# Two reorderings in an eight-core gated state-space and mixture-of-experts kernel: the statistics of x, and the lag of TensorE's sums

## The chip, the cores and the metric

The kernel runs on all 8 cores of one Trainium2 chip, one launch, no exchange between cores. The metric is the device time of the slowest core, in microseconds.

## The reference, cut to what matters

```python
for y in (0, 1):                         # two layers
    x = x + tanh(g_xattn[y]) * ssm_y(ctx, z=layernorm(x))
    x = x + tanh(g_ffn[y])   * moe_y(layernorm(x))

def ssm(hidden, z):                      # hidden 256 x 128, d_inner 256, 16 states
    u = silu(conv4(in_proj(hidden)))     # depends on ctx alone
    dt_lo, B, C = split(x_proj(u))
    delta = softplus(dt_proj(dt_lo) + b)
    # scan over the 256 positions, for each of 16 states n:
    #   s = s * exp(delta * A[n]) + delta * u * B[n];   y += s * C[n]
    return (y + D * u) * silu(z)         # only z depends on x
```

x is 4 x 256 x 256, ctx 4 x 256 x 128. Layer 0's experts are 14 of 176 wide with a shared one of 352, layer 1's are 16 of 128 with a shared one of 256; two experts are taken for each token. Everything is float32.

## The kernel before

Two cores share a sequence of 256 tokens. Both compute the whole of layer 0, each its own 128 tokens at the end of layer 1. The order of the work on every engine is written out by hand: a prologue for each engine, then one list of steps made by `order()`, which every engine walks, taking the steps that have a part for it. An engine works its queue in order, and semaphores tie the engines together.

The prologue makes u, delta and du (= delta * u) of layer 0. PE multiplies ctx with the input weights. ACT starts the four taps of the convolution (`first_tap`, L842), DVE adds the other three for each of two halves of the channels (`conv`, L1262). ACT takes tanh, `silu_conv` (L1269) gives u. PE's `proj` and `dt` give B, C and the raw time step. B and C are cut into three bf16 pieces for PE: ACT makes the high one, POOL the rest of it (`less_high`, L620), DVE the cast of that (`split_b(0, 1)`, L1278), POOL the last (`less_mid`, L625). The softplus is `dt_exp` on ACT (L866), `softplus_start` on DVE (L1286 and L614), `softplus_part` (L1296), a logarithm on ACT between two loads of its table (L871, L889, L891), and the sum on DVE (L1304). DVE also takes the mean and variance of x for the first norm: two `stats` (a memset to `pause` and BATCH_NORM_STATS2, L1330), two `moments` (a memset, the aggregate L1336 and the addition of epsilon L1338). POOL turns these into 1/std much later, and `factors` and ACT's `z_norm` use them in units 2 and 4 of the scan.

The scan of layer 0 has 8 units g of two states each. A unit goes through five places:

- `brep g`, `crep g` on PE (L1059): B and C of two states copied to all partitions, B into bank ps_b or ps_x in turn, C into ps_out1. `brep g` waits until the product of unit g-2 has left the bank; `crep g` waits for ACT's copy of C of unit g-1.
- `decay g` on ACT (L917): exp(delta * A).
- `bmul g` on DVE (L1628): du * B into one of 5 `state` buffers; from unit 5 on it waits for the sum of unit g-5, which frees the buffer. Then `scan g` on DVE (L1641).
- `cmul g` on POOL (L645): state * C, with ACT's copy of C (`ccopy`, L816).
- `sum g` on PE (`add_up`, L1087): matmuls against the identity add the unit into ps_out0. The first one also adds D * u (L1070), two matmuls.

In the loop over g the steps stand as ccopy g, decay g+1, bmul g+1, scan g, brep g+2, cmul g, crep g+1, sum g-1. PE's queue around the first sums thus reads brep 3, crep 2, sum 0, brep 4, crep 3, sum 1, brep 5, crep 4, sum 2. Behind the scan come `late`, `gate`, the second norm and layer 0's experts, whose matmuls (L1172, L1213) take PE from 54 to 118 us of the span; the scan of layer 1 runs on DVE, ACT and POOL beside them. Layer 1's experts (L1187, L1229) end the kernel.

SP issues the loads in the order of need: conv_w0, x, conv_w1, ctx of layer 1, the packs, then the experts' weights. The ctx of layer 0 goes over ACT's queue.

Of the kernel before, what the change touches and what calls it, by code (L numbers as in the profile page):

```python
# [30 lines left out]
NH = D // P  # L31
# [5 lines left out]
NQ = NS // 2  # L37
# [13 lines left out]
Z_NORM, X_NORM, NORMS = (0, 4), (2, 6), 7  # L51
# [98 lines left out]
def order():  # L150

    o = []

    o.extend([("brep", 0), ("brep", 1), ("crep", 0), ("decay", 0), ("prep", 1), ("bmul", 0)])
    for g in range(NQ):
        o.append(("ccopy", g))
        if g + 1 < NQ:
            o.extend([("decay", g + 1), ("bmul", g + 1)])
        if g in LATE_AT and LATE_AT[g] != "dt":
            o.append((LATE_AT[g], 1))  # L160
        o.append(("scan", g))
        if g == GATE_UNIT:
            o.append(("factors", 0))
        if g + 2 < NQ:
            o.append(("brep", g + 2))
        if LATE_AT.get(g) == "dt":
            o.append(("dt", 1))
        o.append(("cmul", g))
        if g + 1 < NQ:
            o.append(("crep", g + 1))  # L170
        if g >= 1:
            o.append(("sum", g - 1))
    o.extend([("late", 0), ("sum", NQ - 1)])
    o.extend([("gate", 0), ("rest", 1), ("turn_y", 0), ("renorm", 0), ("turn_x", 0), ("x_parts", 0)])
    o.append(("skip", 1))

# [107 lines left out]
def build(nc, x_in, ctx_in, conv_in, pack_in, wide_in, down_in, row_in, const_in, sel_in, expert_in, out):  # L284
    with ExitStack() as stack:
        def sb(name, shape, dt=F32, on=stack):
            return on.enter_context(nc.sbuf_tensor(name, shape, dt))
# [4 lines left out]
        def sem(name):  # L292
            return stack.enter_context(nc.semaphore(name))


        x = sb("x", [P, NH, D])
# [102 lines left out]
        x_s = sem("x_loaded")  # L399
# [113 lines left out]
        def conv_col(y, name):  # L513
            a, b = CONV[name]
            return conv_w[y][:, a:b]
# [12 lines left out]
        def flat(a):  # L528
            return a.rearrange("p a b -> p (a b)")

        def in_bank(y, h):
            return (ps_gu[0], ps_gu[1], ps_gu[2], ps_b)[2 * y + h]
# [73 lines left out]
        def halve_conv(eng, ops, y):  # L606

            eng.wait_ge(conv_s[y], 16)
            ops.tensor_scalar(flat(conv_half[:, y]), conv_col(y, "conv"), 0.5, None, ALU.mult).then_inc(conv_halved[y], 1)
# [6 lines left out]
        def less_high(eng, ops, y):  # L616

            eng.wait_ge(b_high, y + 1)
            eng.wait_ge(proj_copied, y + 1)
            ops.tensor_tensor(rest[2 * GRP:, y], rest[2 * GRP:, y], bstack[2 * GRP:, y], ALU.subtract).then_inc(b_rest, 1)  # L620

        def less_mid(eng, ops, y):

            eng.wait_ge(b_mid, y + 1)
            ops.tensor_tensor(bstack[3 * GRP:, y], rest[3 * GRP:, y], bstack[3 * GRP:, y],  # L625
                              ALU.subtract).then_inc(b_split, 1)
# [8 lines left out]
        def cmul(eng, ops, g, halves):  # L635
# [9 lines left out]
            return ops.tensor_tensor(states, states, c.broadcast_to([P, halves.stop - halves.start, 2, L]), ALU.mult)  # L645

        steps = order()
        block = stack.enter_context(nc.Block())

# [602 lines left out]
        def _(dve):  # L1252
            def conv(y):

                dve.wait_ge(conv_halved[y], 1)
                for n, k in enumerate(reversed(range(PAD))):
                    for h in range(NH):
                        if n == 0:
                            dve.wait_ge(tap_begun, NH * y + h + 1)
                        else:  # L1260
                            dve.wait_ge(tap_done[h], PAD * y + n)
                        nc.vector.scalar_tensor_tensor(out=xc[:, y, h], in0=in_bank(y, h)[:, k:k + L],  # L1262
                                                       scalar=conv_half[:, y, h, k:k + 1], in1=xc[:, y, h],
                                                       op0=ALU.mult, op1=ALU.add).then_inc(tap_done[h], 1)

            def silu_conv(y):
                for h in range(NH):
                    dve.wait_ge(conv_tanh, NH * y + h + 1)
                    nc.vector.scalar_tensor_tensor(out=u[:, y, h], in0=v_th[:, y, h * L:(h + 1) * L], scalar=1.0,  # L1269
                                                   in1=xc[:, y, h], op0=ALU.add, op1=ALU.mult).then_inc(u_ready, 1)  # L1270

            def split_b(y, part):

                if part == 0:
                    less_high(dve, nc.vector, y)
                elif part == 1:
                    dve.wait_ge(b_rest, y + 1)
                    nc.vector.tensor_copy(bstack[2 * GRP:, y], rest[2 * GRP:, y]).then_inc(b_mid, 1)  # L1278
                else:
                    less_mid(dve, nc.vector, y)  # L1280

            def softplus_start(y):

                w, q = sp_w[:, y], sp_q[:, y]
                dve.wait_ge(dt_exp, y + 1)
                nc.vector.tensor_scalar(q, w, 1.0, -1.0, ALU.add, ALU.add).then_inc(sp_round, 1)  # L1286
                if y == 0:
                    softplus_rest(dve, nc.vector, y)
# [34 lines left out]
            def hold():  # L1323

                nc.vector.memset(pause[:, holds[0]:holds[0] + 1], 0.0)
                holds[0] += 1

            def stats(n, src):
                hold()
                nc.vector.bn_stats(stat[:, n], src).then_inc(stat_done, 1)  # L1330
# [13 lines left out]
                return nc.vector.tensor_scalar(to, src, mv[:, n, 0:1], rstd[:, n:n + 1], ALU.subtract, ALU.mult)  # L1344

            halve_conv(dve, nc.vector, 0)
            conv(0)
            silu_conv(0)
            conv(1)
            dve.wait_ge(x_s, 16)  # L1350
            for t in range(NH):
                stats(Z_NORM[0] + t, x[:, t])
            for t in range(NH):
                moments(Z_NORM[0] + t)

            def a_negate(y):
                dve.wait_ge(a_exp, y + 1)
                nc.vector.tensor_scalar(a_neg[:, y], a_neg[:, y], -1.0, None, ALU.mult).then_inc(a_ready, 1)

            a_negate(0)  # L1360
            split_b(0, 1)
            softplus_start(0)
            softplus_part(0)
            silu_conv(1)
# [255 lines left out]
            for what, arg in steps:  # L1620
# [21 lines left out]
                elif what == "half_scan":  # L1642
                    g, h = arg
# [147 lines left out]
```

## Time and profile before

| | |
|---|---|
| median of 3 runs | 155.62 us (155.26 to 156.05) |
| the profiled execution | 155.36 us, span of its slowest core (core 4) 153.6 us |
| spans of the 8 cores | 151.8 to 153.6 us |
| PE, DVE, ACT, POOL busy | 88%, 80%, 58%, 61% of the span |
| mean granted clock of PE | 0.943 to 0.966 of full speed |

The span runs from a core's first instruction to its last; 1.76 us of the profiled execution's time lie outside it. A row of a timeline gives the start in us from the span's start, the duration, the engine, the line and the operation with its tiles; in square brackets stands how long the engine had sat idle before it and what ended that. All rows are of core 4 unless another is named.

### The profile page before, as it was taken

The page shows a single profiled execution, that of the slowest core. Times are in us where ns is not written, and L with a number is a line of the kernel's source. Part 1 is how long each engine was busy: PE and PEld are TensorE (multiplying, and loading weights), DVE is VectorE, ACT ScalarE, POOL GpSimd, SP SyncE. Part 2 cuts the span into 40 slices and gives each one's busy share as a digit, 9 for nine tenths or more (in the row PEclk, how much of TensorE's full clock was granted, in tenths as well). Part 3 has the DMA queues.
Part 4 walks back from the last instruction along what each step waited for, and adds up shares of the span by engine and source line. Part 5 has one row for each costly group of instructions (what it writes and reads, how often), then busy time and mean ns, then how long its engine had stood idle before and what let it go on. Part 6 is the DMA issues. An engine that isn't in the chain of part 4 may idle for free.

```text
span 153.6 us, 2389 instructions; the slowest of 8 cores (151.8 to 153.6 us)
## 1 busy us (share of the span) xinstructions
PE 134.6 (88%) x661; PEld 96.8 (63%) x663; DVE 123.5 (80%) x278; ACT 88.5 (58%) x202; POOL 93.9 (61%) x87
## 2 busy tenths in 40 slices
PE   6872967995768589989999999999999988999993
PEld 1541433352324289767788788888999634888892
DVE  0399999899999879899889889889855983769662
ACT  3258999579873022376766568396653321594540
POOL 4004166747775460068499998989899711099950
PEclk9997555599999999999999999999999999999999
DMA  4779999999600005999402202102012000000001
GB/s 129 150 252 364 309 252 280 341 318 348 230 5 0 0 0 180 246 287 368 154 2 68 52 22 68 48 20 68 23 50 68 0 0 2 0 0 4 2 0 34
DMA packets 7500, 18.23 MB, mean 119 GB/s; under 512 B 1088, under 2 KB 1856, under 8 KB 7488
## 3 DMA queue, kind: packets, MB, share of 16 engines
q1 hardware_dynamic: 7344, 17.96, 38.3%
q10 hardware_dynamic: 144, 0.13, 0.3%
q8 instruction: 5, 0.08, 0.2%
q14 instruction: 7, 0.06, 0.1%
HBM read 17.96 MB, written 0.13 MB: 118 GB/s over the span
## 4 chain that ended last, share of the span: by engine, by line
PE 58%; DVE 20%; ACT 7%; issue 7%; POOL 4%; DMA 2%; DVEq 0%; ACTq 0%; POOLq 0%
PE ps_gu L1172 20%; PE ps_out L1213 9%; PE ps_gu L1187 7%; PE ps_out L1087 5%; PE ps_out L1229 4%; DVE xc L1262 3%; DMA ctx_t<-ctx_in 2%; DVE state L1641 2%; PE ps_b L1187 2%; PE ps_b L1043 2%; ACT ps_decay L917 2%; POOL state L645 2%; POOL wide_hl L715 2%; PE ps_t L1247 1%; PE ps_gu L1019 1%
## 5 line engine op out<-in xcount | busy, mean ns | idle before, releaser
L1172 PE MATMUL ps_gu<-xn_next,wide_raw 128*128 128x256 f32 (+1 forms) x224 | 42.6, 338 | 0.5 <-ACT xn_next L816 0.5
L1172 PEld LDWEIGHTS ps_gu<-xn_next,wide_raw 128*128 128x128 f32 x224 | 35.0, 191 | 3.7 <-ACT xn_next L816 0.7
L995 ACT ACTIVATE th<-ps_gu 128x256 f32<-128x256 f32 x29 | 11.1, 383 | 26.8 <-PE ps_gu L1172 22.1
L715 POOL TENSOR_TENSOR wide_hl<-wide_raw,wide_hl 128x1024 fp32r<-128x1024 f32 x9 | 21.3, 2371 | 3.8 <-ACT wide_hl L816 3.0
L645 POOL TENSOR_TENSOR state<-state,c_now 128x1024 f32<-128x1024 f32 (+1 forms) x9 | 17.9, 1994 | 8.7 <-DVE state L1641 8.7
L1213 PE MATMUL ps_out<-down_w,hid 128*128 128x256 f32 x88 | 22.5, 384 | 0.1
L1653 DVE TENSOR_TENSOR_SCAN state<-ps_x,state 128x512 f32<-128x512 f32 x16 | 19.6, 1224 | 0.6
L1694 DVE SCALAR_TENSOR_TENSOR th<-th,ps_gu 128x256 f32<-128x256 f32 x29 | 12.1, 417 | 7.0 <-ACT th L995 6.7
L1213 PEld LDWEIGHTS ps_out<-down_w,hid 128*128 128x128 f32 x88 | 15.2, 190 | 2.2 <-issue 0.3
L1087 PE MATMUL ps_out<-state,const 128*128 128x512 f32 x24 | 13.3, 684 | 3.6 <-POOL state L645 3.6
L1641 DVE TENSOR_TENSOR_SCAN state<-ps_decay,state 128x1024 f32<-128x1024 f32 x7 | 16.0, 2283 | 0.0
L733 POOL TENSOR_TENSOR down_lo<-down_w,down_hi 128x512 fp32r<-128x512 f32 x9 | 11.4, 1295 | 6.9 <-DVE cw L1588 6.9
L902 ACT ACTIVATE ps_x<-delta,a_neg 128x255 f32<-128x255 f32 x32 | 13.9, 474 | 1.1 <-DVE state L1653 1.1
L723 POOL TENSOR_TENSOR hid<-hid,z_normed 128x256 f32<-128x256 f32 x17 | 12.3, 730 | 2.7 <-ACT z_normed L816 2.6
L917 ACT ACTIVATE ps_decay<-delta,a_neg 128x255 f32<-128x255 f32 x32 | 13.3, 470 | 1.0 <-DVE state L1641 0.9
L1648 DVE TENSOR_TENSOR state<-du,ps_b 128x512 f32<-128x512 f32 x16 | 10.8, 677 | 0.0
L1087 PEld LDWEIGHTS ps_out<-state,const 128*128 128x128 f32 x24 | 4.7, 214 | 8.9 <-POOL state L645 4.9
L816 ACT ACTIVATE wide_hl<-wide_raw 128x1024 fp32r<-128x1024 f32 x9 | 9.5, 1051 | 0.0
L776 POOL TENSOR_TENSOR acc<-acc,state 128x512 f32<-128x512 f32 x7 | 8.9, 1272 | 0.6
L1603 DVE TENSOR_TENSOR hid<-ps_gu,th 128x256 f32<-128x256 f32 x20 | 8.5, 424 | 0.7
L768 POOL TENSOR_TENSOR state<-state,c_now 128x512 f32<-128x512 f32 x7 | 8.9, 1271 | 0.0
L1059 PE MATMUL ps_b<-bstack,sel 128*128 128x256 bf16 x24 | 5.1, 299 | 3.8 <-POOL bstack L625 2.8
(208 smaller groups left out, 250.1 us busy)
## 6 DMA issues: line engine op xcount, KB each, us to landing
wide_raw<-wide_in SPq DMA_DIRECT2D x20, 512.0 KB, 11.4
down_w<-down_in SPq DMA_DIRECT2D x20, 256.0 KB, 13.5
expert<-expert_in SPq DMA_DIRECT2D x1, 704.0 KB, 13.7
pack<-pack_in SPq DMA_DIRECT2D x2, 273.0 KB, 7.3
conv_w<-conv_in SPq DMA_DIRECT2D x2, 133.0 KB, 3.9
x<-x_in SPq DMA_DIRECT2D x1, 256.0 KB, 3.5
ctx_t<-ctx_in ACTq DMA_DIRECT2D x1, 129.5 KB, 3.6
ctx_t<-ctx_in SPq DMA_DIRECT2D x1, 129.5 KB, 4.9
```

The source lines that it names most:

```text
L645: return ops.tensor_tensor(states, states, c.broadcast_to([P, halves.stop - halves.start, 2, L]), ALU.mult)
L715: nc.gpsimd.tensor_tensor(wide_hl[:, j, 0], wide_raw[:, j, 0], wide_hl[:, j, 1].bitcast(F32), ALU.subtract).then_inc(wide_lo_done, 1)
L723: nc.gpsimd.tensor_tensor(hid[:, i % HID_PLACES], hid[:, i % HID_PLACES], cw_now[:, n % 2], ALU.mult).then_inc(hid_by_pool, 1)
L902: ins = nc.scalar.activation(ps_x[:, i * L + 1:(i + 1) * L], delta[:, 1, h, 1:L], ACT.Exp, scale=a_neg[:, 1, n:n + 1])
L917: ins = nc.scalar.activation(ps_decay[g % 2][:, o + 1:o + L], delta[:, 0, h, 1:L], ACT.Exp, scale=a_neg[:, 0, n:n + 1])
L1087: mm = pe.matmul(ps_out[0][:], ident, unit(g)[:, :, i], start=False, stop=False)
L1172: mm = pe.matmul(gu_bank(arg)[:, out_cols], wide_raw[:, j, 1, first:first + P], xn_next[:, d, tokens], start=(d == 0), stop=(d == NH - 1))
L1187: mm = pe.matmul(gu_bank(arg)[:], xn, w, start=(i == 0), stop=(i == len(prods) - 1))
L1213: mm = pe.matmul(ps_out[tile][:, 0:D], hid[:, arg % HID_PLACES, at:at + P], down_w[:, j, blk * D:(blk + 1) * D], start=(j == blk == 0), st ...
L1641: nc.vector.tensor_tensor_scan(s, a[:], s, 0.0, ALU.mult, ALU.add).then_inc(scan_done, 1)
L1653: nc.vector.tensor_tensor_scan(s, ps_x[:], s, 0.0, ALU.mult, ALU.add).then_inc(scan_done, 1)
L1694: nc.vector.scalar_tensor_tensor(out=th[:, arg % HIDS], in0=th[:, arg % HIDS], scalar=1.0, in1=gu_bank(arg)[:, 0:PIECE], op0=ALU.add, op1= ...
```

## The change

The two `stats` of x move from behind `conv(1)` to ahead of `conv(0)`, with DVE's wait for the load of x (`x_s`). The `moments` stay behind the convolutions, and `split_b(0, 1)` moves from behind `a_negate(0)` to ahead of them. In `order()` the sum of a unit of layer 0 is put behind that of two units later instead of one: PE's queue becomes brep 3, crep 2, brep 4, crep 3, sum 0, brep 5, crep 4, sum 1, and so on, and the last sums are made up behind the loop. No instruction is added or removed.

```diff
--- before.py
+++ after.py
@@ -168,9 +168,9 @@
         o.append(("cmul", g))
         if g + 1 < NQ:
             o.append(("crep", g + 1))
-        if g >= 1:
-            o.append(("sum", g - 1))
-    o.extend([("late", 0), ("sum", NQ - 1)])
+        if g >= 2:
+            o.append(("sum", g - 2))
+    o.extend([("sum", NQ - 2), ("late", 0), ("sum", NQ - 1)])
     o.extend([("gate", 0), ("rest", 1), ("turn_y", 0), ("renorm", 0), ("turn_x", 0), ("x_parts", 0)])
     o.append(("skip", 1))
 
@@ -1344,12 +1344,13 @@
                 return nc.vector.tensor_scalar(to, src, mv[:, n, 0:1], rstd[:, n:n + 1], ALU.subtract, ALU.mult)
 
             halve_conv(dve, nc.vector, 0)
+            dve.wait_ge(x_s, 16)
+            for t in range(NH):
+                stats(Z_NORM[0] + t, x[:, t])
             conv(0)
             silu_conv(0)
             conv(1)
-            dve.wait_ge(x_s, 16)
-            for t in range(NH):
-                stats(Z_NORM[0] + t, x[:, t])
+            split_b(0, 1)
             for t in range(NH):
                 moments(Z_NORM[0] + t)
 
@@ -1358,7 +1359,6 @@
                 nc.vector.tensor_scalar(a_neg[:, y], a_neg[:, y], -1.0, None, ALU.mult).then_inc(a_ready, 1)
 
             a_negate(0)
-            split_b(0, 1)
             softplus_start(0)
             softplus_part(0)
             silu_conv(1)
```

## Rows read from the trace of the kernel before

**Rows 1.** Window: length; busy PE, PEld, DVE, ACT, POOL; clock, DMA, GB/s.

```profile
54.00:118.00 64.00, 62.73 (x368) 53.49 (x368) 55.01 (x113) 37.27 (x94) 48.90 (x43) 1.00 0.34 104
```

**Rows 2.** The chain that ended last: start us, us, what.

```profile
10.22 2.44 DVE xc L1262 x6
...
27.16 3.41 PE ps_out L1087 x4
```

**Rows 3.** The page, its first line.

```profile
span 153.6 us, 2389 instructions; the slowest of 8 cores (151.8 to 153.6 us)
```

**Rows 4.** Timeline of DVE, 12 to 20 us: start, us, engine, line, operation.

```profile
12.59 0.42 DVE L1330 BATCH_NORM_STATS2 stat<-x 128x6 f32<-128x256 f32 x1
...
13.28 0.18 DVE L1336 BATCH_NORM_AGGREGATE mv<-stat 128x2 f32<-128x6 f32 x1
...
14.06 0.29 DVE L1278 CAST bstack<-rest 64x256 bf16<-64x256 f32 x1
14.38 0.43 DVE L1286 TENSOR_SCALAR sp_q<-sp_w 128x512 f32<-128x512 f32 x1
14.84 1.04 DVE L614 TENSOR_TENSOR sp_q<-sp_w,sp_q 128x512 f32<-128x512 f32 x1
...
17.19 0.76 DVE L1304 TENSOR_TENSOR delta<-sp_ln,sp_q 128x256 f32<-128x256 f32 x2
...
18.71 1.22 DVE L1628 TENSOR_TENSOR state<-du,ps_b 128x1024 f32<-128x1024 f32 x1
```

**Rows 5.** Timeline of DVE, 6 us: idle time and releaser stand last.

```profile
6.45 0.48 DVE L1262 SCALAR_TENSOR_TENSOR xc<-ps_gu,conv_half,xc 128x256 f32<-128x256 f32 x1 [2.10 <-ACT xc L842]
```

**Rows 6.** Timeline of SP's queue, the load of x.

```profile
1.15 0.43 SPq L653 DMA_DIRECT2D x<-x_in  x1
```

**Rows 7.** Tile x, core 4, then core 2: from issue to landing.

```profile
DMA to landing us min/median/max: 3.5/3.5/3.5
...
DMA to landing us min/median/max: 4.7/4.7/4.7
```

**Rows 8.** Timeline of DVE of core 2, its first convolution.

```profile
5.60 2.44 DVE L1262 SCALAR_TENSOR_TENSOR xc<-ps_gu,conv_half,xc 128x256 f32<-128x256 f32 x6 [1.59 <-ACT xc L842]
```

**Rows 9.** Timeline of POOL, 12 to 16 us.

```profile
12.19 0.67 POOL L620 TENSOR_TENSOR rest<-rest,bstack 64x256 f32<-64x256 f32 x1 [5.84 <-ACT rest L816]
14.43 0.91 POOL L625 TENSOR_TENSOR bstack<-rest,bstack 32x256 bf16<-32x256 f32 x1 [1.57 <-DVE bstack L1278]
```

**Rows 10.** Timeline of ACT, 13 to 27 us.

```profile
13.22 0.63 ACT L866 ACTIVATE sp_w<-sp_w 128x512 f32<-128x512 f32 x1
...
16.70 1.28 ACT L891 ACT_TABLE_LOAD   x1
18.15 1.67 ACT L917 ACTIVATE ps_decay<-delta,a_neg 128x255 f32<-128x255 f32 x4 [0.17 <-DVE ps_decay L1368]
...
26.26 0.60 ACT L816 ACTIVATE c_now<-ps_out 128x512 f32<-128x512 f32 x1
```

**Rows 11.** Timeline of DVE, 28 to 60 us.

```profile
30.97 1.22 DVE L1628 TENSOR_TENSOR state<-du,ps_b 128x1024 f32<-128x1024 f32 x1 [0.90 <-PE ps_b L1059]
...
34.31 1.20 DVE L1628 TENSOR_TENSOR state<-du,ps_x 128x1024 f32<-128x1024 f32 x1
...
57.28 0.69 DVE L1304 TENSOR_TENSOR delta<-sp_ln,sp_q 128x512 f32<-128x512 f32 x1
```

**Rows 12.** Timeline of PE, 25 to 33 us.

```profile
25.25 1.91 PE L1070 MATMUL ps_out<-skip,const 128*128 128x512 f32 x2
26.95 3.62 PE L1087 MATMUL ps_out<-state,const 128*128 128x512 f32 x4
...
30.92 1.88 PE L1087 MATMUL ps_out<-state,const 128*128 128x512 f32 x4
```

**Rows 13.** A window of half a microsecond, columns as in the first group.

```profile
30.50:31.00 0.50, 0.50 (x6) 0.42 (x5) 0.03 (x1) 0.00 (x0) 0.50 (x1) 0.90 0.81 240
```

**Rows 14.** Timeline of PE of core 7.

```profile
26.75 2.31 PE L1087 MATMUL ps_out<-state,const 128*128 128x512 f32 x4
```

## The prediction

> **What bounds the kernel now.** I read the window of layer 0's experts first [rows 1]: PE is busy 62.73 of 64 us at the full clock, so from 54 us on PE's queue sets the pace, and nothing in the diff touches it. What is won before 54 us is kept only if PE's work there simply starts earlier; the DMA share of 0.34 in that window says that weights don't hold it. Next the chain of waits [rows 2]: in the prologue it goes through DVE, and at 27.16 us it runs for 3.41 us through PE's sums of the scan. Third the spans [rows 3]: 151.8 to 153.6 us over the cores. The slowest one counts, so an edit has to be priced on the latest core.
>
> **Edit 1, the statistics.** Timeline of DVE [rows 4]. The two stats take DVE from 12.59 to 13.28 us, 0.69 us. Taken out there, DVE is free at 12.59 and goes to the cast (L1278), which waits for POOL's L620. That one ends at 12.19 + 0.67 = 12.86 us [rows 9] and doesn't move, since ACT feeds it. So the cast starts at about 12.92 and is through at 13.24 (14.38 - 14.06 = 0.32 from the cast's start to its follower). Moments and a_negate take what they took from 13.28 to 14.06, 0.78 us: 14.02 us. Then L1286, whose input from ACT is there at 13.22 + 0.63 = 13.85 us [rows 10]. It now starts at 14.38, so the first term is **0.36 us**: of 0.69 us taken away a wait for POOL eats 0.33.
>
> The second term is the duration of L614, DVE's subtraction of two 128x512 tiles. It took 1.04 us at 14.84 [rows 4], while POOL's L625 ran from 14.43 to 15.34 [rows 9]; DVE's sum of two such tiles at 57.28 took 0.69 us [rows 11]. POOL's L625 waits for the cast, so it moves from 14.43 to 14.43 - (14.06 - 12.92) = 13.29 and is over by 13.29 + 0.91 = 14.20, while L614 starts at 14.02 + 0.46 = 14.48. The overlap is gone, and I take 1.04 - 0.69 = **0.35 us**. Bounds: nothing, if the 1.04 has another reason; on the other side no more than 0.35. The new overlap is POOL's L625 with the small moments. Nothing here shows whether these are held; if so, a_negate comes no later than after 14.20 and the first term is nearly all lost (L1286 at about 14.38), so 0 to 0.36 for that term.
>
> The Trainium skill, SBUF — State Buffer, Who interferes with whom, says the same of the pair: a VectorE tensor_tensor with both inputs in SBUF and a GpSimd op that reads SBUF exclude each other for a whole instruction. It speaks against the change as well, since a tensor_scalar can take the shared pair too; by it L625 at 13.29 could hold the second moment and a_negate, the loss just bounded.
>
> Does the rest follow 0.71 us earlier? L1304 would start at 17.19 - 0.71 = 16.48; ACT's logarithms end at 16.70, where the table load begins [rows 10], and its first half is done some 0.45 us before, so both halves are served in time. The decays of unit 0 can't start before the table load ends at 17.98, 0.17 earlier than they did, and take 1.67 us to 19.65 [rows 10]. DVE's first bmul comes at 18.00 instead of 18.71 and its second behind it, each of some 1.2 us [rows 4], so the first scan isn't due before 20.2. ACT keeps up.
>
> The new place of the stats: they need x. Core 4 issues its load at 1.15 us [rows 6] and it lands 3.5 us later [rows 7], at 4.65. Both stats take 0.69 us and a tail of 0.08 (0.42 for the second less half of 0.69), so they end at 5.42; DVE sits idle until 6.45 there, for 2.10 us [rows 5]. Hidden, with 1.0 us to spare. On core 2 it lands 4.7 us after an issue at the same time, 5.85, and the stats end at 6.62, but the convolution begins at 5.60 [rows 8]: 1.02 us late, and all of the prologue hangs on it. If that cover is gone on the slowest core, each microsecond costs one.
>
> **Edit 2, the lag of the sums.** DVE's bmul 4 waits 0.90 us for PE [rows 11]. PE had brep 4 behind the matmuls with D * u, 1.91 us, and sum 0, 3.62 us [rows 12]. That is twice the 1.88 us of sum 1 [rows 12], because the clock rises only at 30.55: 0.90 in the window from 30.5 [rows 13] is a mean of the 1.2 GHz level before and the 2.4 GHz one after. In core 7 it rises earlier, sum 0 takes 2.31 us [rows 14], and there DVE doesn't wait. With the new order brep 4 stands ahead of sum 0, right behind crep 2, and is done near 26 us, long before bmul 4 asks for it. Second edit: **0.90 us** on core 4, nothing on a core whose clock rises early.
>
> What is late next? crep 3 waits for ACT's copy of unit 2, done at 26.26 + 0.60 = 26.86 [rows 10], some 0.15 us earlier with the decays. Behind it stand now the D * u matmuls and sum 0, so PE pauses about 1.1 us where it had worked. Then crep 3 to 27.2, D * u to 28.9 (spacing 26.95 - 25.25 = 1.70), sum 0 half at the low clock to 30.6 and half at the high one to 31.5, brep 5 to 31.9. bmul 5 was at 34.31 [rows 11] and is due 1.61 earlier, at 32.7: 0.8 us to spare. It also needs the buffer of unit 0, which sum 0 frees at 31.5. Sum 1 and brep 6 follow by 34.4, bmul 6 is due at 36.0. At the scan's end the sums of units 4 and 5 wait for POOL as before, so the last sum and `gate` move with DVE and POOL. No term against.
>
> **The sum.** Core 4: 0.36 + 0.35 + 0.90 = 1.61, span 153.6 - 1.61 = 152.0. Core 2: 151.8 + 1.02 - 0.71 = 152.1. The slowest core is then near 152.1, a gain of 1.5, and the profiled execution's 155.36 becomes 153.9. Its own time lies 0.26 under the median of the three runs; by the median, 155.62 - 1.5 = **154.1 us**. The cores change places from run to run with their loads and clocks, so I treat 0.3 either way as open even if each term holds.
>
> **Rivals.**
> - Only part comes: L614 stays at 1.04 or the moments are held by POOL, or the slowest core is one that never waited for brep 4. Gain 0.7 to 0.9, 154.8 us. For it: core 7's row; against: the slowest core is slowest just because it waits.
> - Late x: x lands on the slowest core as late as on core 2, gain 1.61 - 1.02 = 0.6, 155.0 us. It ends on the other side once x lands after 6.45 + 1.61 - 0.77 = 7.3 us, 6.1 us after its issue against the 3.5 and 4.7 here: slower than before, a microsecond for each. At 8.3 us it gives 156.6.
> - The clock stays low: PE's pause of 1.1 us ahead of crep 3 puts off its rise. At the low clock a sum takes 3.4 us [rows 2] and with its two reps a unit needs about 4 on PE against DVE's 3.34 a unit (34.31 - 30.97). If the rise comes near 36 us, bmul 6 waits 0.45 for sum 1 and brep 6; near 41 us the waits reach the 1.61 gained, and later it is slower, up to 158 us. Against it: PE has work without a break from 26.9 us on, and before the change it rose at 30.55 when PE had worked from 25.25 on [rows 12, 13]. The Trainium skill, TensorE: Matmul & The Clock Gate, What's actually happening, has the throttled state as the default that activity releases; by it the new pause costs a delay of the rise, not a lasting low clock, and the trace agrees with its rise at the end of a busy stretch.
> - No effect: the stall moves to another wait ahead of 54 us, or the time is set behind it. 155.6 us. Little for it: between bmul 4 and bmul 5 DVE has no idle time (3.34 us for 1.22 and a scan), so it is the pace there, and behind it PE is at 98% [rows 1, 11].
>
> **How the numbers follow.** Both edits at or near full price 0.60, 153.3 to 154.7; part 0.16; late x 0.13, of which 0.03 slower; clock 0.06, of which 0.04 slower; none 0.05. The range takes in the partial cases and late x: from 155.26 (the lowest run) - 1.61 - 0.3 = 153.3 up to 155.5. A measurement here tells 0.5%, 0.78 us, from no change. Faster by more: 0.60 + 0.07 + 0.04 = 0.71; slower by more 0.07; within 0.22.
>
> **What would show it.** Right: stats at about 4.7 us on core 4, ahead of the first convolution step, with DVE's idle time there shorter and its end unmoved; a wait of some 0.3 us for POOL's L620 ahead of the cast; L614 at 0.7 us; bmul 0 0.7 us earlier against the convolution's start; no wait ahead of bmul 4; D * u and sum 0 from about 27 us. Wrong: the convolution's first step released by x or starting after 6.6; L614 still near 1.04; a_negate started only when POOL's L625 ends; new waits of bmul 5 to 7 for PE; a clock at half beyond 34 us.

## The result and the profile after

| | before | after |
|---|---|---|
| median of 13 runs each, same chip | 155.57 us | 154.25 us |
| profiled execution; its slowest core (core 4) | 155.36; 153.6 us | 153.74; 151.8 us |
| spans of the 8 cores | 151.8 to 153.6 us | 150.9 to 151.8 us |
| first step of the convolution to the first gate (L1411), mean of the 8 cores | 42.93 us | 41.73 us |

The ratio is 0.9913, 95% interval 0.989 to 0.9936: 1.3 us, or 0.9%, faster. The forecast was 154.1. Ratios and intervals leave out the runs in a slower state, and can so differ from the quotient of two medians: in the set of experiments with the changed kernel again and three variants of it, pairs of cores fell to a granted clock of 0.81 from about 59 us on and the run then took 167 us (8 of 8 runs of the changed kernel there, 5 of 13 of the one before), so that from this set I use only the cores that were not touched.

I read the page of the changed kernel first, the line of the sums of the scan in its list of groups (busy, mean ns of one, then the idle time before them and what ended it):

```profile
L1087 PE MATMUL ps_out<-state,const 128*128 128x512 f32 x24 | 12.7, 655 | 0.5 <-POOL state L645 0.5
```

Core 4 is the slowest again, 1.8 us shorter than in [rows 3]. PE's idle time ahead of the sums is 0.5 us, where the page of the kernel before has 3.6. The chain that ended last, where [rows 2] showed 2.44 us of the convolution and 3.41 us of sum 0:

```profile
4.04 2.01 issue
...
6.74 2.04 DVE xc L1262 x5
...
29.05 2.96 PE ps_out L1087 x4
```

Sum 0 is still on it, for 2.96 us, and what stands ahead of the convolution is now DVE waiting for x: "issue" is idle time whose end the profile can't put down to an instruction, here the landing of a load. Next the prologue on DVE, core 4, to be laid beside [rows 4, 5]:

```profile
6.05 0.42 DVE L1330 BATCH_NORM_STATS2 stat<-x 128x6 f32<-128x256 f32 x1 [2.01 <-issue]
...
6.74 2.42 DVE L1262 SCALAR_TENSOR_TENSOR xc<-ps_gu,conv_half,xc 128x256 f32<-128x256 f32 x6
...
12.86 0.29 DVE L1278 CAST bstack<-rest 64x256 bf16<-64x256 f32 x1 [0.24 <-POOL rest L620]
...
13.29 0.18 DVE L1336 BATCH_NORM_AGGREGATE mv<-stat 128x2 f32<-128x6 f32 x1
...
13.95 0.42 DVE L1286 TENSOR_SCALAR sp_q<-sp_w 128x512 f32<-128x512 f32 x1
14.40 0.69 DVE L614 TENSOR_TENSOR sp_q<-sp_w,sp_q 128x512 f32<-128x512 f32 x1
...
17.93 1.22 DVE L1628 TENSOR_TENSOR state<-du,ps_b 128x1024 f32<-128x1024 f32 x1
```

The statistics stand ahead of the convolution, and it can't start before they end. The cast waits 0.24 us for POOL, the moments follow it, L1286 starts at 13.95 instead of 14.38, L614 takes 0.69 us instead of 1.04, and bmul 0 starts at 17.93 instead of 18.71. POOL in the same stretch, beside [rows 9]:

```profile
12.15 0.67 POOL L620 TENSOR_TENSOR rest<-rest,bstack 64x256 f32<-64x256 f32 x1 [5.37 <-ACT rest L816]
13.23 0.67 POOL L625 TENSOR_TENSOR bstack<-rest,bstack 32x256 bf16<-32x256 f32 x1 [0.41 <-DVE bstack L1278]
```

L625 ends at 13.90, half a microsecond before L614 begins, and takes 0.67 us where it took 0.91. Before, L625 had begun 0.05 us behind L1286 and L614 within L625 [rows 4, 9], and both were longer than they are here. While L625 runs, the aggregate takes 0.18 us as in [rows 4]: the small moments are not held. ACT, beside [rows 10]:

```profile
16.67 1.28 ACT L891 ACT_TABLE_LOAD   x1
17.96 1.27 ACT L917 ACTIVATE ps_decay<-delta,a_neg 128x255 f32<-128x255 f32 x3
```

Its table load starts at 16.67 us, where it started at 16.70. DVE is 0.78 us earlier at bmul 0, ACT only 0.19 at the decays, for which it now waits for nothing but its own load.

The end of the old stall, on DVE, beside [rows 11]:

```profile
29.20 1.21 DVE L1628 TENSOR_TENSOR state<-du,ps_b 128x1024 f32<-128x1024 f32 x1
...
32.53 1.19 DVE L1628 TENSOR_TENSOR state<-du,ps_x 128x1024 f32<-128x1024 f32 x1
```

No bracket stands behind either: bmul 4 and bmul 5 follow DVE's own work. PE beside [rows 12]:

```profile
25.06 0.64 PE L1059 MATMUL ps_b<-bstack,sel 128*128 128x256 bf16 x2
26.73 0.61 PE L1059 MATMUL ps_out<-bstack,sel 128*128 128x256 bf16 x2 [1.03 <-ACT c_now L816]
27.13 1.92 PE L1070 MATMUL ps_out<-skip,const 128*128 128x512 f32 x2
28.84 3.16 PE L1087 MATMUL ps_out<-state,const 128*128 128x512 f32 x4
31.84 0.38 PE L1059 MATMUL ps_x<-bstack,sel 128*128 128x256 bf16 x2
```

brep 4 runs at 25.06, 5.3 us earlier than before, where it stood here:

```profile
30.37 0.50 PE L1059 MATMUL ps_b<-bstack,sel 128*128 128x256 bf16 x2
```

In the changed kernel PE then pauses 1.03 us for ACT's copy of C and takes D * u from 27.13. The clock rises late:

```profile
31.00:31.50 0.50, 0.50 (x2) 0.10 (x1) 0.50 (x1) 0.00 (x0) 0.50 (x1) 0.59 0.82 306
54.00:118.00 64.00, 63.20 (x366) 53.72 (x365) 55.46 (x114) 37.75 (x93) 48.56 (x42) 1.00 0.33 104
```

A mean of 0.59 in the half microsecond from 31.0 puts the rise at 31.4 ((1.00 - 0.59) / 0.50 of 0.5 us after 31.0), where it was at 30.6 before. Worked out in the same way for all cores, it comes at 27.3 to 30.6 us before, 28.7 in the mean, and at 28.5 to 31.4 in the changed kernel, 30.3 in the mean. PE is as full in the experts' window as in [rows 1], and from the gate to the end the cores take the time that they took (mean 103.6 us in both). So all of the gain is made ahead of the gate.

### The profile page after: what moved, and what is told of

Same layout as the page of the kernel before. It is cut to its first block, busy times and chain, and to the rows that moved or that the text cites. A ratio compares the mean times of both kernels' runs of the same rounds, so it can differ in the third digit from the quotient of the medians.

```text
span 151.6 us, 2391 instructions; the slowest of 8 cores (150.9 to 151.8 us)
## 1 busy us (share of the span) xinstructions
PE 134.3 (89%) x663; PEld 96.3 (64%) x663; DVE 123.2 (81%) x278; ACT 88.5 (58%) x202; POOL 93.7 (62%) x87
## 4 chain that ended last, share of the span: by engine, by line
PE 60%; DVE 14%; ACT 10%; issue 7%; DMA 4%; POOL 3%; SPq 1%; DVEq 0%; ACTq 0%; POOLq 0%
PE ps_gu L1172 20%; PE ps_out L1213 9%; PE ps_gu L1187 7%; PE ps_out L1229 4%; PE ps_out L1087 4%; DMA ctx_t<-ctx_in 4%; ACT ps_decay L917 2%; PE ps_b L1043 2%; PE ps_b L1187 2%; PE ps_t L1247 2%; POOL wide_hl L715 2%; DVE state L1628 1%; DVE state L1641 1%; PE ps_b L1059 1%; PE ps_out L1070 1%
## 5 line engine op out<-in xcount | busy, mean ns | idle before, releaser
L723 POOL TENSOR_TENSOR hid<-hid,z_normed 128x256 f32<-128x256 f32 x17 | 12.2, 729 | 2.8 <-ACT z_normed L816 2.0
L1087 PE MATMUL ps_out<-state,const 128*128 128x512 f32 x24 | 12.1, 628 | 0.5 <-POOL state L645 0.5
L1187 PE MATMUL ps_gu<-wide_hl,xn_hi 128*128 128x512 f32 x28 | 7.9, 404 | 0.5 <-issue 0.5
```

What stands on the lines that cost most here:

```text
L723: nc.gpsimd.tensor_tensor(hid[:, i % HID_PLACES], hid[:, i % HID_PLACES], cw_now[:, n % 2], ALU.mult).then_inc(hid_by_pool, 1)
L1087: mm = pe.matmul(ps_out[0][:], ident, unit(g)[:, :, i], start=False, stop=False)
L1187: mm = pe.matmul(gu_bank(arg)[:], xn, w, start=(i == 0), stop=(i == len(prods) - 1))
```

## The experiments

All figures "from the convolution" are times from the start of its first step on a core, as a mean over the eight cores of one profile; they take out most of the scatter in the landing of the loads. This table carries most of what follows:

| us from the convolution's start | bmul 0 | first decay (ACT) | D * u (PE) | bmul 4 | gate |
|---|---|---|---|---|---|
| before | 12.11 | 11.56 | 18.66 | 23.86 | 42.93 |
| edit 1 alone (second run) | 11.48 | 11.52 | 18.62 | 23.69 | 42.76 |
| edit 2 alone (second run) | 12.14 | 11.59 | 20.76 | 23.41 | 42.47 |
| both | 11.35 | 11.38 | 20.55 | 22.62 | 41.73 |

The other profile of each kernel gives from the convolution to the gate 42.96 us for edit 1, 42.61 for edit 2 and 42.09 for both.

Two things stand behind these means. First, the cores fall into two groups 0.31 us apart: before, bmul 0 comes at 11.95 us on four cores and at 12.26 on four. In the second group the clock was still low while PE made the convolution's input (2.0 us or more for the four matmuls of L1019, 1.6 or less in the first group), and DVE waits for ACT a second time behind its first step (core 4 before):

```profile
7.15 2.05 DVE L1262 SCALAR_TENSOR_TENSOR xc<-ps_gu,conv_half,xc 128x256 f32<-128x256 f32 x5 [0.22 <-ACT xc L842]
```

The changed kernel has 11.2 and 11.5 us, again on four cores each, so edit 1 is worth 0.76 us in either group. Second, a bracket doesn't show all of a stall. From bmul 0 to bmul 4 it takes 11.28 us where nothing waits (cores 0 and 7 before, all cores with both edits). Counted from that, bmul 4 is late on six cores before, by 0.98 us on core 4 and by 0.47 in the mean of the eight; the brackets show five cores and 0.39.

**Edit 1 alone.** The changed kernel with the old lag:

```diff
-        if g >= 2:
-            o.append(("sum", g - 2))
-    o.extend([("sum", NQ - 2), ("late", 0), ("sum", NQ - 1)])
+        if g >= 1:
+            o.append(("sum", g - 1))
+    o.extend([("late", 0), ("sum", NQ - 1)])
```

> The statistics ahead of the convolutions and the cast moved, sums lagging one unit as before. My theory: DVE's first bmul comes 0.7 us earlier, but brep 4 still stands behind sum 0 and its end hangs on the clock, so on a late-clock core the stall ahead of bmul 4 grows by up to those 0.7 us; gain 0.3 to 0.7 us on the slowest core, about 155.1 us. Rival, that the edits add up independently: gain 0.7 and an unchanged stall of at most 0.90 us.

Measured: 156.87 us, where before had 156.63 on that chip (6 and 29 runs, too scattered for an interval). DVE of core 4:

```profile
30.66 1.22 DVE L1628 TENSOR_TENSOR state<-du,ps_b 128x1024 f32<-128x1024 f32 x1 [1.60 <-PE ps_b L1059]
```

bmul 4 waits 1.60 us for PE. It waits on all eight cores, 1.01 us in the mean of the brackets, where before it waited on five, 0.39 in the mean. The 0.3 to 0.7 us that I expected didn't show. Again, on another chip and beside edit 2:

> The first edit alone once more, as the first time fell on a chip with wide scatter. Theory: the wait ahead of bmul 4 takes back what the prologue gained (1.0 us in the mean over cores against 0.4 before), 0 to 0.4 us faster than before. Rival, additive edits: 0.7 us faster.

Measured: 155.79 us against 155.51, ratio 1.0002 (0.9967 to 1.0037). No gain in the metric, at the lower end of what was expected. In this profile bmul 4 waits on seven cores, 0.83 us in the mean. PE of core 6:

```profile
24.32 0.61 PE L1059 MATMUL ps_out<-bstack,sel 128*128 128x256 bf16 x2 [0.79 <-ACT c_now L816]
24.73 1.91 PE L1070 MATMUL ps_out<-skip,const 128*128 128x512 f32 x2
26.43 3.52 PE L1087 MATMUL ps_out<-state,const 128*128 128x512 f32 x4
29.79 0.38 PE L1059 MATMUL ps_b<-bstack,sel 128*128 128x256 bf16 x2
```

And its DVE:

```profile
30.28 1.22 DVE L1628 TENSOR_TENSOR state<-du,ps_b 128x1024 f32<-128x1024 f32 x1 [1.33 <-PE ps_b L1059]
```

The table tells why. The edit brings bmul 0 forward by 0.63 us, but not PE: D * u starts 18.62 us from the convolution instead of 18.66, because crep 2 ahead of it waits for ACT's copy of C (0.79 us in the rows of PE), and ACT's decays don't come earlier (11.52 instead of 11.56), since they hang on its own table loads. With lag 1, brep 4 stands behind D * u and sum 0 on PE. So DVE arrives earlier at a product whose input comes when it came: bmul 4 at 23.69 instead of 23.86. What is lost on the way, 0.63 - 0.17 = 0.46 us, is the growth of the mean stall from 0.47 to 0.93, counted from the 11.28 us (0.39 to 0.83 by the brackets).

**Edit 2 alone.** The kernel before with the new lag:

```diff
-        if g >= 1:
-            o.append(("sum", g - 1))
-    o.extend([("late", 0), ("sum", NQ - 1)])
+        if g >= 2:
+            o.append(("sum", g - 2))
+    o.extend([("sum", NQ - 2), ("late", 0), ("sum", NQ - 1)])
```

> The sums lag two units, the prologue is that of before. My theory: no wait ahead of bmul 4 on any core, L614 still 1.04 us; gain 0.9 us on the cores that stalled and 0 on the others, about 0.7 us on the slowest core, 154.9 us. Rival, that the pause of PE ahead of crep 3 costs a late clock and waits of bmul 5 or 6: no gain.

Measured: 156.70 us, ratio 0.9996 (0.9967 to 1.0026). No wait ahead of bmul 4 on any core. Again, beside edit 1:

> The second edit alone once more. Theory: no wait ahead of bmul 4, from the first convolution step to the first gate 42.3 to 42.6 us on every undisturbed core (42.5 to 43.6 before), 0.4 to 0.9 us faster than before. Rival: no gain, as the first time on the clock of the whole kernel.

Measured: 155.36 us, ratio 0.9996 (0.9961 to 1.0032). PE of core 5:

```profile
25.66 0.64 PE L1059 MATMUL ps_b<-bstack,sel 128*128 128x256 bf16 x2
...
27.73 1.91 PE L1070 MATMUL ps_out<-skip,const 128*128 128x512 f32 x2
29.44 3.49 PE L1087 MATMUL ps_out<-state,const 128*128 128x512 f32 x4
```

DVE of the same core:

```profile
15.17 1.04 DVE L614 TENSOR_TENSOR sp_q<-sp_w,sp_q 128x512 f32<-128x512 f32 x1
...
30.31 1.21 DVE L1628 TENSOR_TENSOR state<-du,ps_b 128x1024 f32<-128x1024 f32 x1
```

The stall is gone and L614 is at 1.04, as it must be without the move of the cast. From convolution to gate the cores gain 0.46 us, the mean stall of 0.47 that before had. That is 0.3%, which the metric can't tell from nothing: the interval reaches from 0.6 us faster to 0.5 slower. The mean span of all cores over all runs of that chip at the full clock is a finer measure: 152.62 us before, 152.55 with edit 1, 152.27 with edit 2. So edit 2 alone brings some 0.35 us there (0.09 is the standard error of the difference) and edit 1 nothing that can be told.

Together the two edits gain 1.20 us, and 0.17 + 0.46 is only 0.63. The arithmetic of both: 0.76 us at bmul 0, which nothing now takes back, and 0.47 of stall, 1.23 in all.

**The cast alone.** Before, with only the cast moved:

```diff
             conv(1)
+            split_b(0, 1)
             dve.wait_ge(x_s, 16)
...
             a_negate(0)
-            split_b(0, 1)
```

> The kernel before with nothing but the cast L1278 moved ahead of the statistics and moments; sums lag one unit. My theory: DVE waits 0.3 us for POOL's L620, and gets 0.35 us back because L614 (0.69 us) no longer meets POOL's L625; no change of the time, 155.6 us within 0.2, with L614 at 0.69 us. Rival, that 1.04 us is L614's own length in this place: L614 stays 1.04 and the kernel is 0.3 us slower.

Measured: 156.44 us, ratio 0.9974 (0.9943 to 1.0006), no change that the runs can tell, as expected. DVE of core 0:

```profile
12.34 0.29 DVE L1278 CAST bstack<-rest 64x256 bf16<-64x256 f32 x1 [0.23 <-POOL rest L620]
...
14.57 0.69 DVE L614 TENSOR_TENSOR sp_q<-sp_w,sp_q 128x512 f32<-128x512 f32 x1
```

L614 falls to 0.69 us by the cast's move alone. So the second term of edit 1 is real, and its cause is the overlap with POOL's L625, not the statistics. bmul 0 comes no earlier for it. Four cores wait 0.23 us for POOL's L620 ahead of the cast, which now stands directly behind the convolutions, and these have bmul 0 at 11.9 to 12.2 us from the convolution, where before had 11.95 and 12.26. The other four wait 0.66 to 1.48 us there; in the mean bmul 0 comes at 12.5. Waits of 0.6 us and more stand on two cores each in the first profile of edit 1 and in the second of both, so they aren't the cast's alone.

**The statistics early, the cast left behind the moments.** The changed kernel with lag 1, as in the first experiment, and:

```diff
             conv(1)
-            split_b(0, 1)
             for t in range(NH):
                 moments(Z_NORM[0] + t)
...
             a_negate(0)
+            split_b(0, 1)
```

> Statistics ahead of the convolutions, but the cast left behind the moments; sums lag one unit. My theory: DVE has no wait for POOL's L620, moments fill it; L1286 is bound by ACT at 13.85, about 0.1 us earlier than in the first kernel of this call, and L614 meets the end of POOL's L625 (begins about 14.3 us, POOL till 14.4 to 14.6), 0.7 to 0.95 us long. Time within 0.2 us of the first kernel of this call. Rival, that the cast's move is what pays: 0.3 us slower than it.

Measured: 157.40 us, ratio 1.0007 (0.9972 to 1.0041). DVE of core 1:

```profile
12.53 0.29 DVE L1278 CAST bstack<-rest 64x256 bf16<-64x256 f32 x1
13.05 0.80 DVE L1286 TENSOR_SCALAR sp_q<-sp_w 128x512 f32<-128x512 f32 x1 [0.23 <-ACT sp_w L866]
13.88 0.69 DVE L614 TENSOR_TENSOR sp_q<-sp_w,sp_q 128x512 f32<-128x512 f32 x1
```

Its POOL:

```profile
12.89 0.67 POOL L625 TENSOR_TENSOR bstack<-rest,bstack 32x256 bf16<-32x256 f32 x1 [0.87 <-DVE bstack L1278]
```

L614 is free, but L1286 now overlaps L625 and takes 0.80 us instead of 0.42. The hold moved one instruction up: 0.38 us again, and not to L614, where I had expected it. L625 began before L1286 here and kept its 0.67 us. So it is on four cores; on the other four L1286 waits 0.66 us for ACT and takes 0.43. On this core it comes with a wait of 0.23 us for ACT's exponential. bmul 0 comes 11.84 us from the convolution in the mean, 11.52 in edit 1 alone on the same chip. The cores scatter by more than that (11.5 to 12.5 and 11.2 to 11.9), but on cores with no other delay it is 11.48 against 11.20 in the one group and 11.78 against 11.50 in the other. The cast's place is worth about 0.3 us at bmul 0, and nothing that shows in the time of the run.

**The changed kernel again, and three variants of it.** No edit for the first:

> The changed kernel itself again, beside its variants. My theory, that the lag pays twice (it removes the stall ahead of bmul 4 and lets the earlier prologue through): 1.2 to 1.5 us faster than before, no wait ahead of bmul 4 on any core, at most 0.3 us ahead of bmul 5. Rival, that the gain belongs to the other chip's clocks: under 0.5 us.

Measured: 167.03 us, with four cores at a clock of 0.81 behind 59 us. The cores that were not touched have a mean span of 151.6 us, where those of before have 152.6 beside them. No wait ahead of bmul 4, at most 0.26 us ahead of bmul 5. In its profile the cores take 42.09 us to the gate, not 41.73: two of them wait 0.66 and 0.75 us for L620.

The second puts D * u and sum 0 into PE's pause ahead of crep 3, in the changed kernel:

```diff
+        if g == 2:
+            o.append(("sum", 0))
         o.append(("cmul", g))
         if g + 1 < NQ:
             o.append(("crep", g + 1))
-        if g >= 2:
+        if g >= 3:
             o.append(("sum", g - 2))
```

> The changed kernel with sum 0 (and the D*u matmuls) put between brep 4 and crep 3, all other sums lagging two units. My theory: PE's pause of 1 us ahead of crep 3 is gone, sum 0 ends about 1.3 us earlier, brep 5 follows by 31.4 us at the latest and no core waits ahead of bmul 5; 0 to 0.2 us faster than the changed kernel on the slowest core. Rival: crep 3 now ends near 31 us, ACT's copy of C and decay 4 behind it come too late for scan 4 (due near 33.6): slower by up to 0.5 us.

Measured: 167.24 us on the same chip; untouched cores 151.5 us. PE of core 6, whose lines stand two lower in this kernel:

```profile
25.07 1.91 PE L1072 MATMUL ps_out<-skip,const 128*128 128x512 f32 x2
26.77 2.67 PE L1089 MATMUL ps_out<-state,const 128*128 128x512 f32 x4
29.28 0.38 PE L1061 MATMUL ps_out<-bstack,sel 128*128 128x256 bf16 x2
```

PE works through, the clock rises at 27.0 to 28.8 us on all cores but one instead of 28.5 to 31.4 (28.9 to 33.4 for the changed kernel beside it), and sum 0 takes 2.67 us here. In the mean of the cores the rise comes at 28.4 us (28.4 to 28.9 in three profiles with sum 0 here), where the five with the pause and x in its usual place have 30.3 to 31.3 and the five with the old order of the sums 28.7 to 29.3, so it is the pause that puts it off. But crep 3 comes later, at 29.28 us, and ACT sits idle for 1.35 us before its copy; the next scans still start on time. No gain: nothing was waiting for sum 0 any longer.

The third loads the halves of x by two queues, SP's and ACT's, each half's statistics waiting for its own:

```diff
-            load(x[:], x_in, x_s)
+            load(x[:, 0], x_in[:, 0], x_s[0])
...
+            act.dma_start(x[:, 1], x_in[:, 1]).then_inc(x_s[1], 16)
...
-            dve.wait_ge(x_s, 16)
             for t in range(NH):
+                dve.wait_ge(x_s[t], 16)
                 stats(Z_NORM[0] + t, x[:, t])
```

> The changed kernel with x loaded in two halves of 128 KB, the second over ACT's queue behind the ctx. My theory: the statistics no longer hold the first convolution on the cores where x lands late (3 of 8 in the changed kernel's profile, by 0.3 to 0.6 us), 0 to 0.3 us faster. Rival: the second load takes from ctx and conv_w0 and their landing, and with it the convolution, comes 0.3 us later on all cores.

Measured: 167.04 us, untouched cores 151.6 us; the one run with no touched core took 156.05. Tile x on core 6, from issue to landing of its two loads:

```profile
DMA to landing us min/median/max: 4.6/4.7/4.7
```

Over the cores the halves land 3.2 to 4.7 us after their issue, the whole tile of the changed kernel 3.3 to 4.9. A load of half the size is not there sooner in a way that these profiles show. Both variants together:

> Both edits of the two kernels before together. My theory: the sum of their effects, 0.1 to 0.5 us faster than the changed kernel. Rival: nothing beyond the changed kernel, since neither waits on the slowest core.

Measured: untouched cores 151.4 us; the two runs with no touched core took 154.6 and 154.7 us, ratio 0.9943 (0.9912 to 0.9974). No better than the change itself.

**Fewer idle matmuls.** The sum-0 variant, with fewer of the matmuls that only keep PE busy around the second half's input projection: three instead of six ahead of it, one instead of three behind it:

```diff
-            keep_warm(ps_out[1], 6)
-            in_proj(1)
             keep_warm(ps_out[1], 3)
+            in_proj(1)
+            keep_warm(ps_out[1], 1)
```

> The kernel with sum 0 ahead of crep 3, and 3 and 1 idle matmuls in place of 6 and 3 around in_proj of layer 1. My theory: in the profiles so far the slowest cores of the changed kernel are those whose clock is low from the start, where six idle matmuls take 2.8 us and hold in_proj and proj behind them by 1.1 to 1.4 us; with three no core has more than 42.1 us from its first convolution step to the first gate (41.5 to 42.9 before), and the slowest core gains up to 1 us over the changed kernel. Rival: the clock falls earlier on the other cores and the projections take twice as long there: nothing gained or 0.5 us lost.

Measured: 154.06 us against 155.51, ratio 0.9909 (0.9873 to 0.9945); slowest core in the mean of the runs 152.3 us, where the changed kernel has 152.2 on the first chip. It repeats the gain on another chip and adds none. No core takes more than 42.05 us to the gate, as expected, but the changed kernel had at most 41.86 in its first profile.

**x late.** The changed kernel with x issued behind conv_w1 and the ctx of layer 1:

```diff
-            load(x[:], x_in, x_s)
...
+            load(x[:], x_in, x_s)
             load(pack[0][:], pack_in[0], pack_s[0])
```

> The changed kernel with x loaded third instead of first behind conv_w0 (behind conv_w1 and the ctx of layer 1), issued 0.95 us later. The rival of the prediction that ends slower: x lands near 5.6 to 6.8 us, the first convolution step starts at landing + 0.77 us, 0.2 to 1.3 us later than ACT would let it, and the time grows by as much: 0.5 to 1.0 us slower than the changed kernel, the gain mostly gone. If x isn't on the path the time is that of the changed kernel.

Measured: 157.71 us, ratio 1.0137 (1.0069 to 1.0206): slower than before in its four runs, and 3.5 us above the changed kernel's 154.25 on the first chip. I had expected both less lateness and a lower price. Core 1, DVE:

```profile
7.35 0.42 DVE L1330 BATCH_NORM_STATS2 stat<-x 128x6 f32<-128x256 f32 x1 [3.88 <-issue]
...
8.04 2.42 DVE L1262 SCALAR_TENSOR_TENSOR xc<-ps_gu,conv_half,xc 128x256 f32<-128x256 f32 x6
...
16.09 0.43 DVE L1286 TENSOR_SCALAR sp_q<-sp_w 128x512 f32<-128x512 f32 x1 [0.76 <-ACT sp_w L866]
```

x lands 4.8 to 5.8 us after an issue that is itself 0.9 us later, and the convolution starts at 8.1 us in the mean instead of 6.0. From there to the gate it takes 42.69 us instead of 41.73. PE of core 1 shows the first part of that extra microsecond:

```profile
11.13 1.10 PE L1026 MATMUL ps_x<-u,pack 128*128 128x256 f32 x4 [2.62 <-DVE u L1269]
12.69 2.07 PE L1036 MATMUL ps_t<-xdt,pack 9*128 9x256 f32 x4 [0.46 <-ACT xdt L816]
```

It sits idle for 2.62 us ahead of the projection. The windows of that core (length; busy PE, PEld, DVE, ACT, POOL; clock, DMA, GB/s) show the granted clock:

```profile
11.00:12.00 1.00, 0.87 (x4) 0.67 (x4) 0.89 (x3) 0.83 (x2) 0.00 (x0) 1.00 1.07 399
12.00:12.50 0.50, 0.23 (x2) 0.00 (x0) 0.50 (x2) 0.23 (x1) 0.00 (x0) 0.81 1.01 360
12.50:14.00 1.50, 1.31 (x3) 1.12 (x4) 1.43 (x4) 1.01 (x4) 0.55 (x1) 0.50 1.04 350
```

The clock falls from 1.00 to 0.50 at about 12.3 us (a mean of 0.81 in the half microsecond up to 12.5), and dt, the four matmuls of L1036, takes 2.07 us. On core 4 of the changed kernel it took 1.12:

```profile
11.39 1.12 PE L1036 MATMUL ps_t<-xdt,pack 9*128 9x256 f32 x4 [0.46 <-ACT xdt L816]
```

ACT waits for dt, 1.23 us in the case of core 1, and DVE's L1286 0.76 us for ACT. So 2.1 us of delay cost 3.1 us at the gate, 1.5 for each. Taken as a straight line between the two kernels, the gain of 1.2 us is used up when the convolution starts 0.8 us late in the mean of the cores; no run lies in between.

## Why the prediction was right

**Edit 1 on core 4.** From the cast on, each step of it stands in the rows of the changed kernel: the cast at 12.86 (12.92 forecast), the wait for POOL 0.24 (0.33), L1286 at 13.95 (14.02), L614 0.69 us at 14.40 (14.48), bmul 0 at 17.93 (18.00). The lower bound, moments held by POOL, did not come: the aggregate kept its 0.18 us beside L625. That these times agree to 0.1 us is in part luck. The statistics were to run at 4.7 us in DVE's idle time and ran at 6.05, and the convolution started at 6.74 instead of 6.45. But before it had lost some 0.3 us behind its first step, which it now didn't, so the first half ended at 9.16 us against 9.20. What doesn't hang on this is the comparison by groups, 0.76 us against 0.71. Where the forecast leaned on the Trainium skill, SBUF — State Buffer, Who interferes with whom, the trace agrees for the large instructions: L614 at 1.04 beside L625 and at 0.69 without, L1286, a tensor_scalar, at 0.80 beside it and at 0.42 without. The instruction that began later is the longer one: L625 kept its 0.67 us where it began ahead of L1286 and took 0.91 where it began behind it. That this 0.24 comes from L1286 and not from L614 is read from the order alone. The page has the hold of a whole instruction under VectorE's two-port modes; of a tensor_tensor with two inputs in SBUF it says that it contends, and here L614 lost 0.35 us to an overlap of 0.50. For the small ones of DVE the hold that the page's rule would allow can't be seen here.

**Edit 2.** No wait ahead of bmul 4 on any core, brep 4 at 25.06, a pause of 1.03 us (1.1 forecast), D * u at 27.13 ("to 27.2"). Right in its mechanism. Two of its numbers were off. Its bmul 5 was to have 0.8 us to spare, with the clock rising at 30.6 us as before. That step failed: with PE's pause the clock rose at 31.4 on core 4 and 1.6 us later in the mean of the cores (30.3 against 28.7). It cost little, as only brep 5 and the buffer of unit 0 hang on sum 0. On core 4 sum 0 ended at 32.0 and brep 5 (31.84 + 0.38) was through 0.3 us before DVE asked for it. On core 0 it was late, the only wait of DVE for PE left in the scan:

```profile
31.72 1.22 DVE L1628 TENSOR_TENSOR state<-du,ps_x 128x1024 f32<-128x1024 f32 x1 [0.23 <-PE ps_x L1059]
```

And the 0.90 us is core 4's price. In the mean of the cores the stall was 0.47 us, and two of eight had none.

**The sum.** The slowest core was to gain 1.5 and gained 1.3 in the median of the runs (1.8 in the two profiles, which is the luck of single executions). The 1.5 was the distance from core 4 before, 153.6 us, to core 2 after, 152.1, held by a late x. Core 2 was not held, x was late on core 4 instead, and the slowest core had 151.8 in the profile and 152.2 in the mean of the 13 runs. So the nearness of that step is luck. The miss of 0.2 lies within the 0.3 that was left open. The term of the sum that was too large for a typical core is the stall: 0.90 us, read on the core with the longest path from convolution to gate of that execution (43.60 us, mean 42.93). From the means over the cores the same sum gives 0.76 + 0.47 = 1.23, against the 1.20 measured to the gate and the 1.3 of the runs. That the slowest core of a typical run is not the one with the longest stall would explain it, but no run shows that by itself.

**What the sum hid.** Term by term the prediction reads as if edit 1 brought 0.71 us and edit 2 another 0.90. Alone, neither is worth anything that the metric shows (1.0002 and 0.9996), and only edit 2 shows in the mean span of the cores, by 0.35 us. Edit 1 needs edit 2, since the stall ahead of bmul 4 would have eaten its gain; that follows from two steps that the prediction had, that the decays come only 0.17 us earlier and that brep 4 stands behind matmuls which wait for ACT, but it did not put them together. The sum for both is untouched by it, as the stall is gone in whatever size.

**The rivals.** *Only part comes*: L614 fell and the moments were not held; its third condition, a slowest core that never waited for brep 4, can hold in some runs (two cores of eight never waited). *Late x*: it happened, on the slowest core, and with it a sign named for being wrong, a convolution released by x and starting after 6.6 us. x landed 4.9 us after its issue on core 4; the first of ACT's two instructions for this half was through at about 5.5 us, the second at 5.96 (ACT, L842):

```profile
4.94 1.02 ACT L842 ACTIVATE xc<-ps_gu,conv_half 128x256 f32<-128x256 f32 x2 [2.50 <-PE ps_gu L1019]
```

The convolution started at 6.74 us, some 1.1 later than the first of them would have let it. On core 2, which had shown the late load before [rows 7, 8], it was hidden:

```profile
4.72 0.42 DVE L1330 BATCH_NORM_STATS2 stat<-x 128x6 f32<-128x256 f32 x1 [0.67 <-issue]
...
6.16 0.48 DVE L1262 SCALAR_TENSOR_TENSOR xc<-ps_gu,conv_half,xc 128x256 f32<-128x256 f32 x1 [0.67 <-ACT xc L842]
```

Three cores of eight were held by x. It cost the time of the run little: without core 4 the slowest core would have had 151.7 us instead of 151.8, and the convolution began at 6.01 us in the mean of the cores, 5.98 before. The price named for it, one for one, is too low where it is large; the run with x late shows 1.5, because the delay also drops PE's clock ahead of dt. *The clock stays low*: the pause put its rise off, by 0.8 us on core 4 and by 1.6 in the mean, but it rose at 31.4 us at the latest, and at 33.4 in the second profile, ahead of the 36 us from which this rival had a price. *No effect* fell with the ratio.

## What to carry to other kernels

Before adding up the gains of two edits, ask of each engine in the loop whether it moves with the edit: an engine brought forward only meets its next wait if the one that feeds it hangs on a third. An instruction needed soon should stand ahead of long work that is not, and that can be worth too little by itself to be measured and yet be what keeps another gain. Read a stall on all cores, not on the slowest of one execution, before it enters the sum.

## What the runs showed of the hardware

- Work of DVE and POOL on large tiles in SBUF holds the other up, both ways: L614, begun within L625, took 1.04 us and 0.69 without the overlap; L625, begun 0.05 us behind L1286, took 0.91 and 0.67 without; L1286, begun 0.16 us behind L625, took 0.80 and 0.42 without, while L625 kept its 0.67. Instructions of 128 x 6 and 128 x 1 (0.18 and 0.15 us) were not stretched.
- The load of x, at the same place of the same queue, landed 3.3 to 4.9 us after its issue from core to core in one execution, and issued two places later 4.8 to 5.8 us.
- An idle time of 2.62 us on PE was followed by a granted clock of 0.50, 1.2 us after it had begun to work again, and four small matmuls took 2.07 us instead of 1.12. The Trainium skill, TensorE: Matmul & The Clock Gate, What's actually happening, has the low clock as the state that PE falls back to without activity; these rows agree.
